# An LSTM and graph-layer kernel: the rounding of inner states on another engine, the last sums in pairs, eight idle products for eleven

**Profiler page.** The page is one execution under the profiler, slowest core; times in us unless marked ns, Lnnn a source line. Parts: engine busy times, 40 slices in busy tenths (PEclk is TensorE's granted clock), DMA queues, the critical chain, the costliest instruction groups (busy, mean ns, idle before and its releaser), DMA issues.

```text
span 723.7 us, 10638 instructions
## 1 busy us (share of the span) xinstructions
PE 707.5 (98%) x3773; PEld 457.7 (63%) x3773; DVE 605.4 (84%) x1203; ACT 540.3 (75%) x1200; POOL 101.0 (14%) x109
## 2 busy tenths in 40 slices
PE   8999999999999999999999999999999999999985
PEld 5876765776557556667666555556788646654553
DVE  4899886998879889778898897788899888877995
ACT  2686677586868977876778886887897887776886
POOL 1000000010000222110010020142330100020464
PEclk9999999999999999999999999999999999999999
DMA  6500000210000021012000000012111000000211
GB/s 190 178 30 1 30 7 24 73 45 1 1 1 0 1 88 58 1 59 81 8 30 29 1 2 30 0 59 76 70 64 54 11 19 1 1 17 13 88 45 72
DMA packets 8693, 28.29 MB, mean 39 GB/s; under 512 B 1216, under 2 KB 2368, under 8 KB 7616
## 3 DMA queue, kind: packets, MB, share of 16 engines
q1 hardware_dynamic: 8640, 27.61, 10.9%
HBM read 19.22 MB, written 8.39 MB: 38 GB/s over the span
## 4 chain that ended last, share of the span: by engine, by line
PE 84%; DVE 5%; ACT 5%; POOL 2%; issue 1%; DMA 1%; POOLq 0%; SPq 0%; ACTq 0%; DVEq 0%
PE ps L1117 13%; PE ps L1118 13%; PE ps L1119 13%; PE ps L1091 9%; PE ps L1133 7%; PE ps L1131 7%; PE ps L1132 7%; PE ps L1156 3%; PE ps L1144 3%; PE ps L1157 3%; PE ps L1146 3%; PE ps L1145 2%; POOL rstd L624 2%; ACT room L719 2%; ACT room L721 1%
## 5 line engine op out<-in xcount | busy, mean ns | idle before, releaser
L686 ACT ACTIVATE gate<-ps,gate_bias 128x512 f32<-128x512 f32 (+1 forms) x504 | 294.0, 641 | 58.2 <-PE ps L1133 41.7
L1117 PE MATMUL ps<-h_hi,wih_hi 128*128 128x512 f16 (+1 forms) x408 | 142.1, 348 | 0.2 <-ACT room L721 0.2
L1118 PE MATMUL ps<-h_lo,wih_hi 128*128 128x512 f16 (+1 forms) x408 | 141.8, 348 | 0.0
L1119 PE MATMUL ps<-h_hi,wih_lo 128*128 128x512 f16 (+1 forms) x408 | 141.8, 348 | 0.0
L624 POOL TENSOR_TENSOR rstd<-ssq,minus_half 128x2 f32<-128x2 f32 x64 | 59.3, 950 | 497.3 <-ACT junk_act L703 497.2
L695 ACT ACTIVATE gate<-cell 128x512 f32<-128x512 f32 (+1 forms) x144 | 83.9, 586 | 52.6 <-DVE cell L877 44.7
L1131 PE MATMUL ps<-prev_hi,whh_hi 128*128 128x512 f16 (+1 forms) x288 | 99.8, 347 | 0.0
L1132 PE MATMUL ps<-prev_lo,whh_hi 128*128 128x512 f16 (+1 forms) x288 | 99.8, 347 | 0.0
L1133 PE MATMUL ps<-prev_hi,whh_lo 128*128 128x512 f16 (+1 forms) x288 | 99.8, 347 | 0.0
L719 ACT ACTIVATE room<-ps,rstd 128x384 f32<-128x384 f32 x128 | 76.1, 594 | 16.9 <-POOL rstd L624 16.5
L1117 PEld LDWEIGHTS ps<-h_hi,wih_hi 128*128 128x128 f16 x408 | 39.9, 98 | 40.2 <-issue 6.8
(11 more groups left out here) (94 smaller groups left out, 1268.0 us busy)
## 6 DMA issues: line engine op xcount, KB each, us to landing
xt<-x_lanes SPq DMA_DIRECT2D x8, 1024.0 KB, 4.6
xg<-x SPq DMA_DIRECT2D x15, 512.0 KB, 3.4
out<-v SPq DMA_DIRECT2D x14, 512.0 KB, 2.6
room<-w_ih SPq DMA_DIRECT2D x4, 256.0 KB, 4.5
room<-w_hh SPq DMA_DIRECT2D x3, 256.0 KB, 5.6
out<-v SPq DMA_DIRECT2D x3, 256.0 KB, 2.0
xg<-x SPq DMA_DIRECT2D x2, 256.0 KB, 3.1
out<-v SPq DMA_DIRECT2D x2, 128.0 KB, 1.7
```

The costliest lines, as they stand in the source:

```text
L686: nc.scalar.activation(gate[c % STREAMS][slot_of(unit)][:, g, 0:w], ps[:, BANKS["x", c, unit][j], 0:w], ACT.Tanh if g == GG else ACT.Sigmo ...
L1117: nc.tensor.matmul(o, w_hi[:, g, :], x_hi, start=True, stop=False)
L1118: nc.tensor.matmul(o, w_hi[:, g, :], x_lo, start=False, stop=False)
L1119: last = nc.tensor.matmul(o, w_lo[:, g, :], x_hi, start=False, stop=s == 0)
```

**Timings so far.**

| What | PE | DVE | ACT | POOL |
|---|---|---|---|---|
| busy, us (share) | 707.5 (98%) | 605.4 (84%) | 540.3 (75%) | 101.0 (14%) |
| instructions | 3773 | 1203 | 1200 | 109 |
| busy in the last 34 us, us | 23.79 | 25.10 | 25.06 | 18.10 |

**Computes.**

```python
h = relu(einsum('ts,bsh->bth', adj, x @ Wg0 + bg0))
h = relu(einsum('ts,bsh->bth', adj, h @ Wg1 + bg1))
for p in 1, 2, 3, 4:                       # level p, windows of p positions
    wins = h[:, :nw * p].reshape(B * nw, p, H)
    for s in range(p):                     # steps of the LSTM
        g = wins[:, s] @ Wih[p-1].T + hs @ Whh[p-1].T + bias
        i, f, gg, o = split(g, 4)
        c = sigmoid(f) * c + sigmoid(i) * tanh(gg)
        hs = sigmoid(o) * tanh(c)
    h = h.at[:, last position of each window].set(hs)
x = layernorm(x + h)
g = einsum('bjf,kfo->kbjo', x, W)          # three products, k = 0, 1, 2
x = layernorm(x + diag(adj) g[0] + triu(adj, 1) g[1] + tril(adj, -1) g[2] + bias)
```

**Change tried.** 72 of the 136 `hc` tokens, those of inner states, leave DVE's list for ACT's, which has a new branch for them; the 64 others stay on DVE. `a/7.84` with its `rr`, `vv`, `ss`, `rb`, `o` becomes `a/7.a2` and `a/7.82`. `WARM_UP` goes from 11 to 8. All five lists are ordered anew throughout; of these the diff below shows the parts around the first tokens and the last recurrent step. `HALVED` is empty, so `in_halves` holds for level 1 alone, as before, and `u % 2` is `u`.

```diff
-WARM_UP = 11
+WARM_UP = 8
+HALVED = ()
+FINAL = ("430", "432", "433")
...
     "PE": """
...
-        a/5.84:7 w/6.1:6 w/6.0:5 w/6.2:4 w/6.3:3 a/5.c4:7 w/6.7:2 w/6.4:6 x/7.430:0153 r/7.430 w/6.5:4 w/6.6:7
-        a/6.04:5 w/6.b:3 w/6.9:4 w/6.8:5 w/6.a:6 a/6.44:2 w/6.d:7 w/6.c:0 w/6.f:1 w/6.e:6 a/6.84:2 w/7.3:3 w/7.0:7
...
+        w/5.f:6 w/5.d:1 w/5.c:0 a/5.84:3 w/6.0:2 w/6.1:7 w/6.2:0 w/6.3:6 a/5.c4:1 w/6.7:3 x/7.430:5471 r/7.430
+        w/6.4:2 w/6.5:0 w/6.6:1 a/6.04:6 w/6.9:7 w/6.b:0 w/6.8:2 w/6.a:1 a/6.44:6 w/6.c:3 w/6.d:7 w/6.e:2 w/6.f:5
...
-        w/7.d:7 w/7.c:4 w/7.e:5 w/7.f:3 a/7.84:6 a/7.c2:2 a/7.e2:3
...
+        w/7.8:0 w/7.9:2 a/7.44:6 w/7.d:3 w/7.c:4 w/7.f:5 w/7.e:1 a/7.a2:2 a/7.82:0 a/7.c2:0 a/7.e2:1
...
     "ACT": """
...
-        act/7.420f act/7.420o sq/5.d sq/5.c ev/5.c th/7.420 ev/5.d sq/6.0 sq/6.1 sq/6.2 sq/6.3 ev/6.1 ev/6.0 ev/6.3
-        ev/6.2 sq/6.4 sq/6.7 act/7.430g act/7.430i act/7.430f act/7.430o sq/6.5 sq/6.6 th/7.430 ev/6.5 ev/6.4 ev/6.7
...
+        sq/6.1 hc/7.420 sq/6.2 sq/6.0 sq/6.3 ev/6.1 ev/6.0 ev/6.3 ev/6.2 sq/6.7 act/7.430g act/7.430i act/7.430f
+        act/7.430o sq/6.4 sq/6.5 sq/6.6 th/7.430 ev/6.5 ev/6.4 ev/6.6 ev/6.7 sq/6.b sq/6.8 sq/6.9 sq/6.a ev/6.9
...
+        act/7.311i th/6.321 act/7.311f act/7.311o th/7.311 hc/7.311 act/6.320g act/6.320i act/6.320f act/7.310g
...
     "DVE": """
...
-        bb/. wg/. zl/0.0 bc/. gb/. eh/0.0 wl/.2 zl/0.1 ey/0.0 eh/0.1 wl/.3 ey/0.1 el/0.0 wc/. zl/1.0 el/0.1 wl/.4
...
+        bb/. zl/0.0 wg/. bc/. gb/. eh/0.0 wl/.2 zl/0.1 ey/0.0 eh/0.1 wl/.3 ey/0.1 el/0.0 wc/. zl/1.0 el/0.1 wl/.4
...
-        vv/7.84 ss/7.84 rr/7.c2 vv/7.c2 rr/7.e2 ss/7.c2 o/7.84 vv/7.e2 ss/7.e2 o/7.c2 o/7.e2
...
+        rr/7.82 o/7.44 vv/7.a2 ss/7.a2 vv/7.82 ss/7.82 rr/7.c2 o/7.a2 vv/7.c2 o/7.82 rr/7.e2 ss/7.c2 vv/7.e2 ss/7.e2
...
+                elif kind == "hc":
+                    p, s, u = (int(d) for d in what)
+                    stream = c % STREAMS
+                    if s == p - 1:
+                        new, hi = (positions(a[stream], what) for a in (h32, h_hi))
+                    else:
+                        new, hi = (shaped(a, what) for a in (gate[stream][slot_of(what)][:, GI, :], prev_hi[stream][u % 2]))
+
+                    if at := fresh("h_new", ("hm", c, what)):
+                        act.wait_ge(S["h_new"], at)
+                    nc.scalar.activation(hi, new, ACT.Copy).then_inc(S["h_hi_act"], 1)
```

More of the change, by code:

```diff
@@ L81 @@
[L81 to L82 removed]
+        x/0.100:670 gh/1.0:45 gz/1.1:23 gy/1.0:45 x/0.102:167 gh/1.1:23 x/0.101:014 x/0.103:567 x/0.200:230
+        gk/1.0:45 gz/2.0:23 gy/1.1:67 x/0.201:104 x/1.100:510 x/1.101:674 x/0.210:2351 x/0.211:0674 r/0.211 r/0.210
+        gk/1.1:23 gh/2.0:45 gz/2.1:67 x/1.102:012 gy/2.0:45 x/0.301:301 x/0.300:672 gk/2.0:01 x/1.103:345
@@ new lines @@
+        w/0.6:5 w/0.7:3 gk/3.0:67 x/2.200:210 x/2.201:435 w/0.2:2 w/0.0:1 x/1.430:6740 r/1.430 x/3.101:356
+        x/3.100:740 w/0.1:7 w/0.3:4 a/0.44:3 w/0.f:0 w/0.c:5 w/0.d:3 x/2.211:6742 r/2.211 w/0.e:1 a/0.04:5 w/0.a:3
+        w/0.b:4 x/2.210:6705 r/2.210 w/0.9:1 gh/3.1:67 gz/4.0:45 w/0.8:0 gy/3.1:67 a/0.c4:2 x/2.301:301 x/2.300:673
+        w/1.6:2 w/1.5:6 gk/3.1:45 gh/4.0:01 w/1.4:7 w/1.7:3 gz/4.1:45 x/2.311:0176 r/2.311 x/2.310:3204 r/2.310
+        x/3.103:157 x/2.321:6320 r/2.321 x/2.320:4157 r/2.320 x/3.201:632 gy/4.0:45 x/3.102:016 x/2.400:732
@@ new lines @@
+        gk/4.0:01 x/3.211:4567 x/3.200:320 r/3.211 x/2.410:1320 r/2.410 x/3.210:4567 r/3.210 x/2.420:1320 r/2.420
+        x/3.300:456 x/3.301:713 x/4.100:204 x/2.430:5713 r/2.430 x/3.310:6204 x/3.311:5713 r/3.310 r/3.311
+        x/4.101:620 gh/4.1:67 gz/5.0:23 a/0.84:5 gy/4.1:67 x/3.320:4102 x/3.321:3567 r/3.321 r/3.320 gk/4.1:67
+        w/1.2:3 w/1.1:2 w/1.3:5 w/1.0:4 x/4.103:106 x/4.102:715 x/3.400:234 a/1.44:0 w/1.e:7 w/1.d:6 w/1.f:4 w/1.c:2
+        gh/5.0:01 a/1.04:3 w/1.9:5 w/1.8:2 x/4.201:634 w/1.b:7 x/3.410:6301 gz/5.1:45 r/3.410 gy/5.0:45 w/1.a:6
@@ new lines @@
+        x/4.211:2301 r/4.211 x/3.420:4567 r/3.420 gk/5.0:45 x/4.200:230 gh/5.1:67 x/3.430:1245 r/3.430 gz/6.0:67
+        x/5.100:301 gy/5.1:45 x/5.101:230 x/4.210:1234 gk/5.1:67 r/4.210 a/1.84:5 w/2.1:4 x/5.102:012 x/5.103:673
+        x/4.300:501 x/4.301:267 x/5.200:350 w/2.0:2 x/5.201:167 w/2.3:3 w/2.2:1 a/1.c4:5 w/2.7:2 x/4.311:4056
+        r/4.311 x/4.310:1374 r/4.310 x/5.210:0561 r/5.210 x/4.320:3740 r/4.320 x/4.321:5613 r/4.321 x/5.300:740
+        x/5.211:5617 r/5.211 x/5.310:3405 x/4.400:617 r/5.310 x/5.301:617 w/2.4:3 w/2.5:4 w/2.6:6 a/2.04:0
@@ new lines @@
+        x/4.410:5174 r/4.410 x/5.320:6032 x/5.311:5174 r/5.311 r/5.320 x/4.420:5176 x/5.321:4032 r/5.321 r/4.420
+        w/2.8:0 w/2.b:1 w/2.a:7 w/2.9:6 x/5.400:432 a/2.44:5 w/2.d:4 w/2.f:1 w/2.e:0 w/2.c:5 a/2.84:3 w/3.2:2
+        x/5.410:6743 r/5.410 x/4.430:5106 r/4.430 x/5.420:7435 r/5.420 w/3.3:4 w/3.1:3 w/3.0:5 a/2.c4:1 w/3.4:0
+        w/3.5:4 w/3.7:2 w/3.6:5 a/3.04:1 w/3.9:3 w/3.8:6 w/3.b:7 x/5.430:2501 r/5.430 w/3.a:4 a/3.44:5 w/3.c:6
+        w/3.f:2 w/3.d:3 w/3.e:0 a/3.84:1 w/4.3:7 w/4.1:5 w/4.2:4 w/4.0:2 gh/6.0:01 a/3.c4:6 gy/6.0:01 w/4.4:5
@@ new lines @@
+        gz/6.1:23 w/4.7:4 w/4.6:6 gk/6.0:01 w/4.5:7 a/4.04:2 w/4.8:3 w/4.9:6 w/4.a:4 w/4.b:5 x/6.101:701 x/6.100:236
+        gh/6.1:45 a/4.44:2 gz/7.0:67 gy/6.1:45 w/4.c:3 w/4.e:2 w/4.d:0 gh/7.0:67 gk/6.1:45 gz/7.1:01 gy/7.0:67
+        x/6.103:345 gh/7.1:67 x/6.102:013 gk/7.0:67 gy/7.1:01 x/6.201:453 x/7.101:674 gk/7.1:01 x/7.100:536
+        x/6.211:7453 r/6.211 x/7.103:016 x/6.200:745 w/4.f:3 x/7.102:016 a/4.84:7 x/7.201:450 w/5.2:1 w/5.3:4
+        x/6.210:3267 r/6.210 x/7.200:504 x/7.211:1326 r/7.211 x/6.300:750 x/6.301:413 w/5.0:2 x/7.210:7654 r/7.210
@@ new lines @@
+        act/0.310g act/0.310i act/0.310f act/0.311g act/0.310o act/0.311i th/0.310 act/0.311f act/1.200g hc/0.310
+        act/0.311o th/0.311 act/1.200i act/1.201g hc/0.311 th/1.200 act/1.201i act/1.200o act/1.201o th/1.201
+        act/0.320g hc/1.200 act/0.320i hc/1.201 act/0.320f act/0.320o act/0.321g act/0.321i th/0.320 act/0.321f
+        act/0.321o th/0.321 act/1.211g act/1.211i act/1.211f act/1.211o act/0.400g act/0.400i th/1.211 act/0.400o
+        th/0.400 hc/0.400 act/1.210g act/1.210i act/1.210f act/1.210o th/1.210 act/0.410g act/0.410i act/0.410f
@@ new lines @@
+        act/0.410o act/1.301g act/1.301i th/0.410 act/1.300g th/1.301 act/1.301o hc/0.410 act/1.300i hc/1.301
+        act/1.300o ez/3.0 th/1.300 act/1.311g act/1.311i hc/1.300 act/1.311f act/1.311o th/1.311 hc/1.311 act/1.310g
+        act/1.310i act/1.310f act/1.310o act/0.420g th/1.310 act/0.420i act/0.420f hc/1.310 act/0.420o th/0.420
+        act/1.320g hc/0.420 act/1.320i act/1.320f act/1.321g act/1.320o act/1.321i th/1.320 act/1.321f act/1.321o
+        th/1.321 act/0.430g act/0.430i act/0.430f act/0.430o act/1.400g act/1.400i th/0.430 act/1.400o th/1.400
@@ new lines @@
+        act/1.430o th/1.430 act/3.100g act/3.100i act/3.101g act/3.100o sq/0.1 sq/0.3 act/3.101i act/3.101o ev/0.1
+        ev/0.3 ev/0.2 ev/0.0 sq/0.d sq/0.c sq/0.f ev/0.c ev/0.d th/3.101 th/3.100 act/2.211g sq/0.e act/2.211i
+        act/2.211f ev/0.f ev/0.e sq/0.a sq/0.b act/2.211o ev/0.a ev/0.b th/2.211 act/2.210g act/2.210i act/2.210f
+        act/2.210o sq/0.9 th/2.210 ez/4.0 sq/0.8 ev/0.8 ev/0.9 act/2.301g act/2.301i act/2.301o act/2.300g
+        act/2.300i act/2.300o sq/1.6 th/2.300 sq/1.5 th/2.301 hc/2.300 ek/3.1 hc/2.301 sq/1.4 sq/1.7 ev/1.4 ev/1.5
@@ new lines @@
+        act/3.211o th/3.211 act/2.410g act/2.410i act/2.410f act/2.410o th/2.410 act/3.210g hc/2.410 act/3.210i
+        act/3.210f act/3.210o th/3.210 act/2.420g act/2.420i act/2.420f act/2.420o act/3.300g act/3.300i th/2.420
+        act/3.301g th/3.300 act/3.301i hc/2.420 act/3.301o th/3.301 act/3.300o act/4.100g hc/3.301 hc/3.300
+        act/4.100i act/4.100o act/2.430g act/2.430i act/2.430f act/2.430o th/2.430 th/4.100 act/3.310g act/3.310i
+        act/3.310f act/3.311g act/3.310o act/3.311i act/3.311f act/4.101g act/3.311o act/4.101i act/4.101o th/3.310
@@ new lines @@
+        act/3.410o th/3.410 sq/1.a hc/3.410 ev/1.a ev/1.b act/4.211g act/4.211i act/4.211f act/4.211o th/4.211
+        act/3.420g act/3.420i act/3.420f act/3.420o th/3.420 ek/5.0 act/4.200g hc/3.420 act/4.200i act/4.200o
+        th/4.200 hc/4.200 act/3.430g act/3.430i act/3.430f act/3.430o th/3.430 ez/6.0 act/5.100g act/5.100i
+        act/5.100o act/5.101g act/5.101i act/5.101o th/5.100 th/5.101 ek/5.1 act/4.210g act/4.210i act/4.210f
+        act/4.210o th/4.210 sq/2.1 act/5.102g act/5.102i act/5.102o act/5.103g th/5.102 act/5.103i act/5.103o
@@ new lines @@
+        act/4.300g th/5.103 act/4.300i act/4.301g act/4.300o act/4.301i th/4.300 act/4.301o act/5.200g hc/4.300
+        th/4.301 sq/2.0 act/5.201g hc/4.301 act/5.200i ev/2.0 ev/2.1 th/5.200 sq/2.2 sq/2.3 act/5.200o act/5.201i
+        sq/2.7 ev/2.2 ev/2.3 act/5.201o th/5.201 act/4.311g hc/5.200 act/4.311i hc/5.201 act/4.311f act/4.311o
```

(99 more changed lines are left out.)

304 lines of the change are left out of this document (94 added, 210 removed).

**Forecast.** The prediction took PE to bound the kernel through its long middle, with gains only at the two ends: 725.46 - 0.5 (start) - 0.64 (one product fewer) = 724.3 us, between 721.5 and 727.2 us.

**Effect.** New time over old: 1.0055, so slower.

The changed kernel took 729.64 us (median of 8 runs, 727.84 to 731.42); the kernel before, run beside it, took 725.34 us (724.34 to 727.35). The ratio is 1.0055, with a 95% interval of 1.0042 to 1.0068: slower by 4.3 us.

A forecast was written before the change was run, and what follows sets the result against it.

The forecast's parts named there:

- Neither engine becomes the limit, and PE stays fed: Long middle, 72 roundings moved to ACT: ACT about 81%, DVE about 80%, neither the limit, PE expected to stay fed.
- the bound of 46: Roundings of inner states: on ACT the 72 cost at most 72 x 0.633 = 46 us, for 27.4 us on DVE.
- ACT's queue delays the inner states, about 728 us: Recurrent steps: PE waits tenths of a microsecond for h in a dozen of 72; slower by over 0.2% had chance 0.21.
- Three fewer idle products: 1.27 us freed, 0.5 us counted: Start: three fewer warm-up products take away 1.27 us if first inputs have landed; possibly slower real products, so 0.5 us counted.
- One entry's product fewer before the last recurrent step: 0.64 us: Before the last recurrent step: PE has one batch entry's product fewer, saving 0.64 us.
- Pairs at the end: zero, give or take half a microsecond: End: pairs replacing the last but one quad add small operations and shorten no nameable link; zero, give or take half a microsecond.

**Why the prediction of a small gain was wrong.**

**The main cause.** The kernel became 4.3 us slower (729.64 for 725.34), and about 2 us of that, nearly half, come from where one token stands in the new order. DVE does the addition of the input for the eight entries 6.8 to 6.f (1.91 us) straight behind two other operations with two operands, ahead of the state that the last recurrent step reads, while POOL's power for the normalisation (`rstd`, 128x2) is waiting to read. In the profiled execution of the change the power takes 3.98 us, where the median of the 64 such powers is 0.86; ACT waits 2.81 us for it and PE 1.84 us for ACT; PE then worked from 677.1 to 680.5 at a granted clock of 0.50, its level of 1.2 GHz. In three more executions with the addition in this place (the change once more, with eleven idle products, with the roundings back on DVE) the first power took 1.5 us, the next one, beside the addition, 2.5, and PE waited 1.23 us. Before, the addition stood ahead of that state as well, but the power that it met began only 0.3 us before its end.

With that addition alone moved behind the new state the kernel took 727.7 us, in a second set of runs 727.5, and with eleven idle products besides 727.5, against 729.6 and 729.1 for the change unaltered. As ratios to the kernel before beside them these are 1.0013, 1.0032 and 1.0022 against 1.0055 and 1.0049. All four measurements with the addition in its place in the change gave 729.1 to 729.6 us, all five with it moved 727.5 to 728.0. With it moved PE's wait there was at most 0.35 us in the five traces. The addition did not hold up the state directly: behind it DVE still waited 2.06 us for ACT before it could make that state.

The Trainium skill, on the page "SBUF — State Buffer", sections "Who interferes with whom" and "Summary: rules for kernel authors", says that a DVE instruction with two SBUF inputs contends with a GpSimd instruction that reads SBUF, and that the one that comes second blocks fully. The trace agrees on the block: with the neighbouring addition moved away, another power took 1.01 us where it had taken 2.64. In one execution it goes further: the power of 3.98 us was not let in after the subtraction that had begun before it, but ended 0.56 us after the last of three operations that follow one another without a gap; here the measurement decides. In the three other executions just named the first power ended 0.56 us after the first of the three, so it was let in there.

**The rest lies mostly in longer work of PE in the new order; no run takes it apart.** Three measurements with the addition moved were still 1.3, 1.9 and 2.8 us above the kernel before beside them. With it moved, the way from the first layer's second product to the first product after the last recurrent step was 665.56 us in one trace, for 664.47 before, although one batch entry's product (0.64 us) had left it: 1.7 us more work or waiting. PE's waits there make only 0.2 us of it (2.7 us for 2.5); the other 1.5 us are PE's busy time, 662.64 us for 661.82 with the 0.64 fewer. All five traces with the addition moved have 662.6 to 663.2 us there, the two of the old order 661.8 and 662.3. Much of it stands where PE goes from a sum over `adj` straight to a batch entry's product: the first matmul then takes 0.63 us to the next one's start, for 0.24 behind another such product, and the new order does so 15 times on this way, the old one 12 times, by an estimate from these numbers 3 x 0.4 = 1.2 us. This is read from the traces; no run puts that part of the order back. One wait of 0.9 us for DVE near 518 us was removed and moved no time, since a wait of 0.44 us arose behind it. The two executions of the old order differ by 1.0 us on this way, and the intervals of the single kernels are 2 us wide, so the split is rough. The mean granted clock was lower too, 0.992 to 0.996 in the eight runs of the change, where the kernel before had medians of 0.997 to 0.999 in its three sets; how much of the loss goes with that beyond the stretch named above is not separated.

**"Neither engine becomes the limit, and PE stays fed."** This step failed, in its second half. The shares came out nearly as forecast: ACT 78% (81 forecast), DVE 80%; the 72 roundings cost 41.7 us on ACT, under the bound of 46. But the prediction reasoned from the move alone and treated the rewritten lists of all engines as neutral. It summed busy time, and the part of the loss that the runs isolate, about 2 us, came from which instructions stood beside each other and made PE wait 1.23 to 1.84 us. PE went short elsewhere as well: in the hundred microseconds from 500 its busy time fell from 99.72 to 99.05, while DVE and ACT were still well short of full.

**The strongest way to the other side, "ACT's queue delays the inner states, about 728 us".** It came near the time, by luck, and named the wrong mechanism. DVE did wait 15.6 us in all, 30 times, for the rounded states from ACT, but between the first layer and the last recurrent step PE never waited for them. With all 72 roundings back on DVE in the new order the kernel took 729.2 us, as slow as the change; in the version with the long addition moved and eleven idle products it took 728.0 with the roundings on DVE and 727.5 with them on ACT. The move is neither the cause nor a visible gain.

**"Three fewer idle products: 1.27 us freed, 0.5 us counted."** This step failed too: no gain and no loss can be seen. The condition that the prediction itself set, that the first inputs have landed, does not hold: in all seven traces with eight products the first bias row landed between 7.6 and 8.2 us, and the freed time became a wait of 0.7 to 1.4 us for it. Where the start ran at the full clock, the first layer's second product came at 16.2 to 16.6 us with eight and at 16.4 to 16.6 with eleven. The kernel before with eight products took 726.9 us, ratio 1.0001 (0.9982 to 1.0019), an interval too wide to exclude half a microsecond; the change with eleven took 729.4.

**"One entry's product fewer before the last recurrent step: 0.64 us."** The product did move, since the part behind the last step holds one more. As that part lasted 41.9 to 42.9 us in two executions of the change and 42.7 before, the shift is no larger than their spread, and no run isolates it. What is certain is that the middle grew by more than the 0.64 us that left it.

**"Pairs at the end: zero, give or take half a microsecond."** Nothing speaks against this: with one product more in it the end lasted 41.9 to 42.9 us in nine executions of the new order, for 42.7 in both of the old. No run isolates the pairs.

**What to carry to other kernels.**

When a change reorders an engine's whole list, do not price the named move alone: look for long two-operand operations of DVE that come to stand in a row beside a small POOL operation on which a PSUM bank's release depends, and put them where POOL has nothing waiting. Count as well how often the new order makes PE change from one kind of product to another. Moving work off an engine that is not the limit bought nothing here, and removing one wait is worth its length only if the displaced instruction isn't in front of the next. Before taking idle work from the start, see what the first real work waits for.

**What the hardware showed that was not expected.**

- A POOL power on 128x2 elements took 0.69 us at its shortest, 0.86 in the median, 3.98 in one execution beside three successive DVE operations with two operands, and 2.5 in three others beside the last of the three; one on 128x4 took 2.64 us beside an addition of 1.92 us and 1.01 without it.
- PE fell to half the clock in the middle of a nearly unbroken run of products: after its wait of 1.84 us the granted clock was 0.50 from 677.1 to 680.5 us; in another execution of the same kernel, where that wait was 1.23 us, there was no such stretch, nor in two more of the new order with the same wait. The Trainium skill says on the page "TensorE: Matmul & The Clock Gate", Part 1, that "the default state is throttled, and activity releases the throttle"; both levels appear here, 1.00 in the hundred microseconds from 500 and 0.50 in that stretch.
- At the start such a stretch (11.5 to 14.9 us, 0.50) came in some executions and not in others of one kernel, and also with eleven idle products (11.1 to 14.6 us, 0.51, behind a wait of 1.09 us). In eleven traces the four with it are those with the longest waits for the first bias row, 0.96 to 1.38 us.
- The first matmul of a batch entry's product took 0.63 us to the start of the next one straight behind a sum over `adj`, and 0.24 us behind another such product.
- The same rounding of 128x512 elements took 662 ns on ACT and 423 ns on DVE.
